# A transformer pair on eight cores: first norm and turn of x by halves, another order of the loads, an earlier warm-up

## What was changed

It does five things. (1) TensorE waits only for the plain identity before it warms up, and for the rounded copy `ident_r` behind it. (2) `normc` and `turn` of x go by halves; the second half's eviction to `hT` is VectorE's, and a projection waits for the half that it reads. (3) The rows of biases and gains lie 128 times in memory, one copy for each partition, where one copy was broadcast by the DMA. (4) The causal masks are loaded and copied behind the last split of expert weights, and the weights of the second attention behind the moves of the keys. (5) The context's load stands ahead of the first weights, and the transpose of the plain context (`turn ctx1`) stands behind `normb caq 0`.

```diff
 ORDER = """
-    resid 0 0; resid 0 1; norma sa; normb sa; normc sa; turn sa; maskr; norma ctx; normb ctx; turn ctx1; kproj 0 0 0;
-    kproj 0 0 1; qproj 0 0 0; qproj 0 0 1; qproj 0 1 1; qproj 0 1 0; kproj 0 1 0; max 0 0 0 0; kproj 0 1 1; vproj 0;
...
+    resid 0 0; resid 0 1; norma sa; normb sa; normc sa 0; normc sa 1; turn sa 0; norma ctx; turn sa 1; normb ctx;
+    kproj 0 0 0; kproj 0 0 1; qproj 0 0 0; qproj 0 0 1; qproj 0 1 1; qproj 0 1 0; kproj 0 1 0; max 0 0 0 0;
+    kproj 0 1 1; watt 1; vproj 0; max 0 0 0 0 *5; max 0 0 0 1; max 0 0 1 1; max 0 0 0 0 *2; max 0 0 0 1;
...
-    norma caq 0; av 0 1 0; normb caq 0; turn ctx; mt 0 1 1 0; wsplit; unit 0 1 0; max 0 1 1 1; unit 0 1 0;
+    norma caq 0; av 0 1 0; normb caq 0; turn ctx1; turn ctx; mt 0 1 1 0; wsplit; unit 0 1 0; max 0 1 1 1; unit 0 1 0;
...
-    fc2 0 0; turn moe 1; fc2 0 0; fc1 0 0; gbias 0 0; wsplit; fc2 0 0 *3; fc1 0 0; route 0 1; rgate 0 1; fc1 0 1;
+    fc2 0 0; turn moe 1; fc2 0 0; fc1 0 0; gbias 0 0; wsplit; maskr; fc2 0 0 *3; fc1 0 0; route 0 1; rgate 0 1;
@@ sync
             sp.dma_start(x[:, :, :], x_in).then_inc(x_loaded, 16)
             sp.dma_start(cols[:, :], cols_in).then_inc(consts_loaded, 16)
+            sp.dma_start(ctx_x[:, 0, :], ctx_in).then_inc(ctx_loaded, 16)
             sp.dma_start(watt[0][:, 0:W_V], watt_in[0, :, 0:W_V]).then_inc(watt_loaded[0][0], 16)
-            sp.dma_start(ctx_x[:, 0, :], ctx_in).then_inc(ctx_loaded, 16)
             sp.dma_start(watt[0][:, W_V:WATT], watt_in[0, :, W_V:WATT]).then_inc(watt_loaded[0][1], 16)
-            sp.dma_start(rows[:, :, :], rows_in.unsqueeze(0).to_broadcast([128, NROW, 128])).then_inc(rows_loaded, 16)
-            for i in range(2):
-                sp.dma_start(w_raw[i][:, :], mask_in[:, i, :]).then_inc(mask_loaded, 16)
-            for part, c in enumerate((slice(0, W_V), slice(W_V, WATT))):
-                sp.dma_start(watt[1][:, c], watt_in[1, :, c]).then_inc(watt_loaded[1][part], 16)
+            sp.dma_start(rows[:, :, :], rows_in).then_inc(rows_loaded, 16)
...
-                    if e == 0:
-
-                        sp.wait_ge(masks_ready, 3)
...
+                elif s[0] == "maskr":
+
+                    sp.wait_ge(w_split, 2 * E)
+                    for i in range(2):
+                        sp.dma_start(w_raw[i][:, :], mask_in[:, i, :]).then_inc(mask_loaded, 16)
                 elif s[0] == "watt":
                     a = s[1]
-                    for h in range(HALVES):
-                        wait_written(sp, ("oproj", a - 2, h))
+                    if a >= 2:
+                        for h in range(HALVES):
+                            wait_written(sp, ("oproj", a - 2, h))
@@ gpsimd
-            pool.wait_ge(xhat_ready, ORD["normc", "sa"] + 1)
+            pool.wait_ge(xhat_ready, ORD["normc", "sa", HALVES - 1] + 1)
@@ scalar
+                if s == ("turn", "sa", 1):
+                    continue
@@ tensor
-            pe.wait_ge(ident_ready, 2)
+            pe.wait_ge(ident_ready, 1)
             for _ in range(WARM_UP):
                 pe.matmul(ps_o[:, 0:128], ident[:, :], ident[:, :], start=True, stop=True)
+            pe.wait_ge(ident_ready, 2)
...
-                    wait_done(pe, ("turn", "sa") if a == 0 else ("turn", "x1", kh))
+                    wait_done(pe, ("turn", "sa", kh) if a == 0 else ("turn", "x1", kh))
@@ vector
+                if s == ("turn", "sa", 1):
+
+                    c, ln = token_columns(tiles_of(s[1:])), COL_LN + 2 * LN_SA
+                    wait_written(dve, s)
+                    dve.tensor_scalar(hT[:, c], bank_of(s)[:, 0:c.stop - c.start], col(ln), col(ln + 1), ALU.mult,
+                                      ALU.add).then_inc(done[RING[s] % BANKS], 1)
```

More of the change, by code:

```diff
@@ L107 @@
 ORDER = """
-    resid 0 0; resid 0 1; norma sa; normb sa; normc sa; turn sa; maskr; norma ctx; normb ctx; turn ctx1; kproj 0 0 0;
-    kproj 0 0 1; qproj 0 0 0; qproj 0 0 1; qproj 0 1 1; qproj 0 1 0; kproj 0 1 0; max 0 0 0 0; kproj 0 1 1; vproj 0;
-    max 0 0 0 0 *5; max 0 0 0 1; max 0 0 1 1; max 0 0 0 0 *2; max 0 0 0 1; mcols 0 0 0 0; max 0 0 0 1 *2; wsplit;
-    max 0 0 1 0; mt 0 0 0 0; max 0 0 0 1 *2; max 0 0 1 0; unit 0 0 0; max 0 0 0 1; max 0 0 1 0; unit 0 0 0;
-    max 0 0 0 1; max 0 0 1 1; wsplit; unit 0 0 0; mcols 0 0 0 1; max 0 0 1 0 *2; av 0 0 0; mt 0 0 0 1; max 0 0 1 0;
@@ L113 @@
[L113 to L117, removed]
@@ L118 @@
-    max 0 1 1 1 *2; mt 0 1 0 0; av 0 0 1; max 0 1 1 0 *2; unit 0 1 0; unit 0 0 1; max 0 1 0 1 *2; max 0 1 1 1;
-    av 0 0 1; otr 0 0 0; unit 0 0 1; max 0 1 1 0; max 0 1 0 1; unit 0 1 0; max 0 1 0 1; max 0 1 1 0; wsplit;
-    unit 0 1 0; mcols 0 1 0 1; av 0 0 1; max 0 1 1 0; oev 0 0 1; unit 0 1 0; otr 0 0 1; mt 0 1 0 1; av 0 1 0;
+    resid 0 0; resid 0 1; norma sa; normb sa; normc sa 0; normc sa 1; turn sa 0; norma ctx; turn sa 1; normb ctx;
+    kproj 0 0 0; kproj 0 0 1; qproj 0 0 0; qproj 0 0 1; qproj 0 1 1; qproj 0 1 0; kproj 0 1 0; max 0 0 0 0;
@@ new lines @@
+    kproj 0 1 1; watt 1; vproj 0; max 0 0 0 0 *5; max 0 0 0 1; max 0 0 1 1; max 0 0 0 0 *2; max 0 0 0 1;
+    mcols 0 0 0 0; max 0 0 0 1 *2; wsplit; max 0 0 1 0; mt 0 0 0 0; max 0 0 0 1 *2; max 0 0 1 0; unit 0 0 0;
+    max 0 0 0 1; max 0 0 1 0; unit 0 0 0; max 0 0 0 1; max 0 0 1 1; wsplit; unit 0 0 0; mcols 0 0 0 1;
+    max 0 0 1 0 *2; av 0 0 0; mt 0 0 0 1; max 0 0 1 0; unit 0 0 0; max 0 0 1 0; unit 0 0 0; max 0 0 1 0; max 0 0 1 1;
+    unit 0 0 0; max 0 1 0 0; max 0 0 1 1; mcols 0 0 1 0; unit 0 0 0; max 0 1 0 1; av 0 0 0; mt 0 0 1 0; max 0 1 0 1;
@@ new lines @@
+    max 0 0 1 1; unit 0 0 0; unit 0 0 1; max 0 0 1 1; max 0 1 0 1; max 0 0 1 1; av 0 0 0; max 0 0 1 1; max 0 1 0 0;
+    unit 0 0 1; max 0 1 0 0; unit 0 0 1; max 0 1 0 1; mcols 0 0 1 1; max 0 1 0 0; av 0 0 0; oev 0 0 0; max 0 1 0 0;
+    unit 0 0 1; mt 0 0 1 1; max 0 1 0 0 *2; normc ctx; unit 0 0 1; max 0 1 0 0; max 0 1 1 0; mcols 0 1 0 0; av 0 0 1;
+    unit 0 0 1; max 0 1 1 1 *2; mt 0 1 0 0; av 0 0 1; max 0 1 1 0 *2; unit 0 1 0; unit 0 0 1; max 0 1 0 1 *2;
+    max 0 1 1 1; av 0 0 1; otr 0 0 0; unit 0 0 1; max 0 1 1 0; max 0 1 0 1; unit 0 1 0; max 0 1 0 1; max 0 1 1 0;
@@ L121 @@
+    wsplit; unit 0 1 0; mcols 0 1 0 1; av 0 0 1; max 0 1 1 0; oev 0 0 1; unit 0 1 0; otr 0 0 1; mt 0 1 0 1; av 0 1 0;
     max 0 1 1 0; aturn 0 0; max 0 1 1 0; mcols 0 1 1 0; unit 0 1 0; oproj 0 0; max 0 1 1 1; resid 1 0; unit 0 1 0;
-    norma caq 0; av 0 1 0; normb caq 0; turn ctx; mt 0 1 1 0; wsplit; unit 0 1 0; max 0 1 1 1; unit 0 1 0;
+    norma caq 0; av 0 1 0; normb caq 0; turn ctx1; turn ctx; mt 0 1 1 0; wsplit; unit 0 1 0; max 0 1 1 1; unit 0 1 0;
     normc caq 0; ckproj 0; av 0 1 0; unit 0 1 1 *2; max 0 1 1 1; turn caq 0; av 0 1 0; max 0 1 1 1 *2; mcols 0 1 1 1;
@@ L132 @@
     aturn 1 1; qzero; fc1 0 0; gturn 0 0; wsplit; oproj 1 1; norma moe 1; normb moe 1; fc1 0 0; normc moe 1; fc1 0 0;
-    fc2 0 0; turn moe 1; fc2 0 0; fc1 0 0; gbias 0 0; wsplit; fc2 0 0 *3; fc1 0 0; route 0 1; rgate 0 1; fc1 0 1;
-    fc2 0 0 *2; fc2 0 1; turn x1 0; watt 3; resid 2 0; fc1 0 1; qproj 2 0 0; kproj 2 0 0; fc1 0 1; fc2 0 1; fc1 0 1;
-    fc2 0 1 *2; wload; max 2 0 0 *2; fc1 0 1; max 2 0 0; fc1 0 1; max 2 0 0; gturn 0 1; fc2 0 1; qproj 2 0 1;
-    fc1 0 1; max 2 0 0; fc1 0 1; fc2 0 1 *2; max 2 0 0; fc2 0 1; gbias 0 1; max 2 0 0 *2; turn x1 1; kproj 2 1 0;
@@ new lines @@
+    fc1 0 1; fc2 0 0 *2; fc2 0 1; turn x1 0; watt 3; resid 2 0; fc1 0 1; qproj 2 0 0; kproj 2 0 0; fc1 0 1; fc2 0 1;
+    fc1 0 1; fc2 0 1 *2; wload; max 2 0 0 *2; fc1 0 1; max 2 0 0; fc1 0 1; max 2 0 0; gturn 0 1; fc2 0 1;
+    qproj 2 0 1; fc1 0 1; max 2 0 0; fc1 0 1; fc2 0 1 *2; max 2 0 0; fc2 0 1; gbias 0 1; max 2 0 0 *2; turn x1 1;
+    kproj 2 1 0; wload; kproj 2 0 1; kproj 2 1 1; max 2 0 1; max 2 0 0 *2; max 2 0 1; max 2 0 0; max 2 0 1 *2;
+    max 2 0 0 *4; max 2 0 1; max 2 0 0; max 2 0 1; mcols 2 0 0; wload; max 2 0 1 *2; mt 2 0 0; max 2 0 1 *3; wload;
@@ new lines @@
+    unit 2 0 0; max 2 0 1 *3; unit 2 0 0; max 2 0 1 *2; mcols 2 0 1; vproj 2; unit 2 0 0; wload; mt 2 0 1;
+    unit 2 0 0; av 2 0 0; unit 2 0 1 *2; wload; av 2 0 0; oev 2 0 0; unit 2 0 1 *2; ckproj 1; av 2 0 1 *2; wload *2;
+    oev 2 0 1; otr 2 0 1; cvproj 1; otr 2 0 0; fill 4; aturn 2 0; fill 3; oproj 2 0; norma ln1; normb ln1; normc ln1;
+    resid 3 0; fill 20; turn ln1; fill 4; qproj 3 0 0; fill 10; max 3 0 0 *2; mcols 3 0 0; fill 7; mt 3 0 0;
+    qproj 3 0 1; unit 3 0 0 *2; fill 4; max 3 0 1 *2; mcols 3 0 1; av 3 0 0; oev 3 0 0; fill 2; mt 3 0 1; fill 3;
@@ L147 @@
+    unit 3 0 1 *2; fill 5; av 3 0 1; oev 3 0 1; otr 3 0 0; otr 3 0 1; fill 4; aturn 3 0; fill 3; oproj 3 0;
+    norma ln2; normb ln2; normc ln2; resid 4 0; fill 20; turn ln2; fill 4; route 1 0; rsoft 1 0; fc1 1 0 *2;
+    rgate 1 0; fc1 1 0 *2; fc2 1 0 *2; fc1 1 0 *2; fc2 1 0; fc1 1 0; gturn 1 0; fc2 1 0 *2; gbias 1 0; fc1 1 0;
+    fc2 1 0 *3; norma ln3; normb ln3; final
 """
@@ L331, in tiles_of @@
         def tiles_of(n):
-            if n[0] in ("caq", "moe", "x1"):
```

(17 more changed lines are left out.)

## The computation

```python
q = _ln(latents, sa_ln_g, sa_ln_b)
x = latents + _mha(q, q, sa_in_w, sa_in_b, sa_out_w, sa_out_b)
qc = _ln(x, ca_q_ln_g, ca_q_ln_b)
kv = _ln(tokens, ca_kv_ln_g, ca_kv_ln_b)
x = x + _mha(qc, kv, ca_in_w, ca_in_b, ca_out_w, ca_out_b)
return _fuse_moe(x, moe_ln_g, moe_ln_b, router_w, router_b, e_fc1_w, e_fc1_b, e_fc2_w, e_fc2_b)
...
x = _layernorm(x + _attn(x, x, x, sa_wq, sa_bq, sa_wk, sa_bk, sa_wv, sa_bv, sa_wo, sa_bo, True), ln1_g, ln1_b)
x = _layernorm(x + _attn(x, encoder_output, encoder_output, ca_wq, ca_bq, ca_wk, ca_bk, ca_wv, ca_bv, ca_wo, ca_bo, False), ln2_g, ln2_b)
x = _layernorm(x + _moe(x, router_w, router_b, e_w1, e_b1, e_w2, e_b2), ln3_g, ln3_b)
```

## Where the time went without the edit

| what | value |
|---|---|
| time, median of 3 runs | 256.65 us (254.43 to 268.63) |
| the profiled execution's own time | 256.07 us |
| span of the profiled execution, core 4 | 254.0 us |
| spans of the 8 cores | 248.9, 250.3, 253.5, 251.3, 254.0, 251.8, 252.2, 251.0 us |
| granted clock of the 8 cores | 0.961, 0.951, 0.929, 0.944, 0.929, 0.944, 0.938, 0.942 |
| busy: PE, DVE, ACT, POOL | 226.1, 158.5, 124.2, 44.9 us |
| PE busy in 0 to 3, 3 to 9.5, 9.5 to 15, 15 to 20 us | 0.00, 6.38, 4.61, 4.38 us |
| DVE busy in 15 to 20, 20 to 24, 24 to 28, 28 to 32 us | 4.86, 3.96, 4.00, 3.96 us |
| granted clock in 20 to 24, 24 to 32, 32 to 36, 36 to 95, 95 to 120 us | 0.95, 0.50, 0.77, 1.00, 0.66 |
| DMA share in 3 to 9.5, 9.5 to 15 us | 0.94, 0.87 |
| first statistics of the context, which waited for its load | 9.08 us |
| keys' move to `k_m`: first DMA issue, first score matmul | 15.00, 17.61 us |

### One profiled run, no edit

The page is one execution under the profiler, slowest core; times in us unless marked ns, Lnnn a source line. Parts: engine busy times, 40 slices in busy tenths (PEclk is TensorE's granted clock), DMA queues, the critical chain, the costliest instruction groups (busy, mean ns, idle before and its releaser), DMA issues. The chain is left out here.

```text
span 254.0 us, 4905 instructions; the slowest of 8 cores (248.9 to 254.0 us)
## 1 busy us (share of the span) xinstructions
PE 226.1 (89%) x1784; PEld 186.2 (73%) x1784; DVE 158.5 (62%) x509; ACT 124.2 (49%) x247; POOL 44.9 (18%) x67
## 2 busy tenths in 40 slices
PE   5897899999999978879999999999888988787991
PEld 5873477667757645567999999999677668666991
DVE  5389999999887574856262536365696333535225
ACT  3391057657678563157682247371703752325750
POOL 3792520000435040015003000000000034001000
PEclk9998589999999995776999999999977999999998
DMA  6964750000020053000030022645300000000000
GB/s 139 270 171 99 218 182 0 3 1 3 3 83 1 3 182 87 0 3 0 4 103 4 10 72 95 169 112 135 73 3 0 0 3 0 3 0 5 0 0 10
DMA packets 7391, 14.28 MB, mean 56 GB/s; under 512 B 883, under 2 KB 1736, under 8 KB 7368
## 3 DMA queue, kind: packets, MB, share of 16 engines
q1 hardware_dynamic: 7368, 13.97, 20.0%
HBM read 12.86 MB, written 0.07 MB: 51 GB/s over the span
## 5 line engine op out<-in xcount | busy, mean ns | idle before, releaser
L571 ACT ACTIVATE P<-ps_sc 128x1024 f32<-128x1024 f32 (+2 forms) x46 | 43.5, 985 | 44.4 <-PE ps_sc L775 32.2
L1030 DVE TENSOR_REDUCE m_raw<-ps_ring 128x1 f32<-128x512 f32 (+1 forms) x96 | 53.0, 595 | 7.3 <-PE ps_ring L713 4.0
L581 ACT ACTIVATE P<-ps_sc,cols 128x256 f32<-128x256 f32 (+1 forms) x96 | 33.8, 444 | 23.2 <-PE ps_sc L880 18.5
L893 PE MATMUL ps_ring<-w,P 128*128 128x128 f32 x320 | 38.3, 275 | 0.0
L893 PEld LDWEIGHTS ps_ring<-w,P 128*128 128x128 f32 x320 | 36.9, 192 | 0.3
L703 PE MATMUL ps_ring<-k_m,q 128*128 128x512 f32 x64 | 27.1, 499 | 1.8 <-DMA k_m<-k_st 0.5
L1174 DVE SCALAR_TENSOR_TENSOR x<-ps_ring,comb,x 128x128 f32<-128x128 f32 x39 | 12.2, 347 | 23.8 <-PE ps_ring L893 23.8
L528 ACT ACTIVATE hi_part<-ps_ring,cols 128x256 fp32r<-128x256 f32 (+2 forms) x40 | 17.5, 524 | 10.4 <-PE ps_ring L663 9.3
L775 PE MATMUL ps_sc<-q,k_m 128*128 128x256 f32 x128 | 21.2, 294 | 0.5 <-DVE q L1065 0.5
L775 PEld LDWEIGHTS ps_sc<-q,k_m 128*128 128x128 f32 x128 | 19.2, 197 | 3.2 <-DVE q L1065 1.1
L805 PE MATMUL ps_of<-P,v_aug 128*32 128x256 f32 (+1 forms) x384 | 21.2, 348 | 0.0
(11 more groups left out here) (163 smaller groups left out, 387.2 us busy)
## 6 DMA issues: line engine op xcount, KB each, us to landing
w<-in_w SPq DMA_DIRECT2D x24, 256.0 KB, 3.6
watt<-in_watt SPq DMA_DIRECT2D x4, 512.0 KB, 5.0
w_raw<-in_w SPq DMA_DIRECT2D x8, 256.0 KB, 3.5
k_m<-k_st SPq DMA_DIRECT2D x8, 128.0 KB, 2.4
rows<-in_rows SPq DMA_DIRECT2D x1, 896.0 KB, 9.6
watt<-in_watt SPq DMA_DIRECT2D x4, 128.0 KB, 5.2
w_raw<-in_mask SPq DMA_DIRECT2D x2, 256.0 KB, 9.5
x<-in_x SPq DMA_DIRECT2D x1, 256.0 KB, 3.4
```

The costliest lines, as they stand in the source:

```text
L571: act.activation(P[t % PRING][0:p, :, 0:w], ps_sc[t % 2][0:p, :, 0:w], ACT.Exp, scale=float(HD) ** -0.5, **hidden_keys).then_inc(wide_done, 1)
L581: ins = act.activation(dst, src, ACT.Gelu, bias=col(COL_B1 + (L * E + e) * NC + c))
L893: ins = pe.matmul(bank[:, i * 128:(i + 1) * 128], hidden(P[t % PRING], L, c)[:, i * 128:(i + 1) * 128], w, start=c == 0, stop=c == NC - 1)
L1030: dve.tensor_reduce(raw[:, t, g, j:j + 1], bank[:, 0:S if a == 0 else S // HALVES], AX.X, ALU.max).then_inc(bank_done, 1)
```

## A guess before measuring

A TensorE chain was taken to bound the start, then VectorE the first attention. Warm-up 1.4 us and halves 0.3 and 0.4 give 2.1, less about 0.3 back: 1.8 off 256.65, so 254.8 us, range 251.0 to 258.0.

## Measured

Change in run time: -1.4%.

The changed kernel takes 252.13 us (median of 19 runs, 250.58 to 265.31) against 256.01 us of the kernel before (19 runs, 253.36 to 268.63). The ratio is 0.9861, 95% interval 0.9840 to 0.9882: 1.4% faster, or 3.6 us. In a few executions the cores of one die run at a lower clock, whatever the kernel (265.31 us is one); the ratios and the means over runs leave such executions out. The profiled execution took 252.48 us; its cores span 250.2, 246.0, 249.8, 250.7, 250.2, 247.3, 248.3 and 250.2 us, where they had 248.9 to 254.0.

The account below looks back on a forecast made before the run.

Parts of the forecast that it names:

- The warm-up holds up the transposes, not the norm: Start, TensorE: normalized x is ready at 7.83 us, but its transposes start at 9.31, in the warm-up's last moments.
- The warm-up keeps its 6.35 us: Start, TensorE: begun at about 1.55 us, it ends at about 7.9, its length as before, moving the transposes some 1.4 us.
- Norm and transposes by halves give 0.7 us and take back 0.3: Before the first key projection: two transposes fewer (0.3 us), half an eviction (0.4); VectorE's half eviction costs about 0.3 back.
- The late masks, the late weights and the rows' layout are worth nothing: Loads: masks are first read 25 us after the last split; weights and rows free little that anything waits for.
- As all engines follow the same list it should reach the end: From start to end of kernel: the net gain of about 1.8 us at the start should carry through.
- The clock as the way to a slower time: Slowest core: another stretch at the lower clock level, 5 us less the 1.8, would end at about 260 us.

## Looking back

### Why the prediction had the direction and half of the size

The prediction said 254.8 us, 1.8 us less than before. The kernel took 252.1 us, 3.6 us less by the ratio of 0.9861. The main cause of the gain is the earlier first key projection, 11.18 to 9.57 us over the eight cores, with what that did to TensorE's clock much later. With the warm-up made eight products longer, so that this projection starts at 11.30 us, and nothing else of the change undone, the kernel took 255.44 us, ratio 0.9998: the whole gain was gone. In the kept traces the clock read 0.50 for about 17 us of the stretch from 90 to 205 us before, 12 us after the change, and 17 us again with the longer warm-up (means over eight cores).

- **The warm-up holds up the transposes, not the norm: right.** With the early warm-up alone the kernel took 252.85 us against 255.61, ratio 0.9915 (0.9878 to 0.9952). The transposes moved from 9.62 to 8.19 us.
- **The warm-up keeps its 6.35 us: off.** Over the eight cores it took 6.66 us before and 7.09 after. Each product takes two passes. From one pass to the next it is 0.213 us at first and 0.112 us later, and the change comes at 6.0 to 8.8 us on the cores of before, at 4.9 to 7.6 after. A start 1.61 us sooner moved that by 0.70 us only. So the transposes came 1.18 us sooner, where 1.4 was said. The Trainium skill says of this, in "TensorE: Matmul & The Clock Gate", Part 1: "the default state is throttled, and activity releases the throttle". The trace agrees: the warm-up begins at the slow rate, 0.213 us, and ends at the fast one, 0.112 us, near the ratio of the two levels, 1.2 and 2.4 GHz.
- **Norm and transposes by halves give 0.7 us and take back 0.3: right in the sum, by luck.** From the transposes to the first projection it took 1.56 us before and 1.13 after, 0.43 us less. But two transposes fewer gave 0.22 us, where 0.3 was said, and the half eviction 0.21, where 0.4 was said: an eviction of half the columns takes 0.56 us and not half of 0.78. Nothing was taken back ahead of this projection. The sum of the start was 1.61 us, where 1.8 was said.
- **The late masks, the late weights and the rows' layout are worth nothing: right.** With these alone the kernel took 255.18 us against 255.61, ratio 0.9993 (0.9960 to 1.0027), although the DMA share in 9.5 to 15 us fell from 0.87 to 0.10.
- **"As all engines follow the same list it should reach the end": this step failed.** It took a shift at the start to reach the end one for one, and put what the clock would do at nothing in the sum. Event by event, 1.61 us at the first projection are 1.42 us at 65 us and 2.54 us at the end. Of the growth, 0.26 us comes at 78 us, where VectorE's splits of the queries for the second attention are delayed less. The rest comes where the clock is low: 0.25 at 95 to 125 us and 0.61 at 185 to 199. With nothing changed but the warm-up's length, 1.73 us at the start were worth 3.07 us over all cores and 3.47 on the slowest.
- **The clock as the way to a slower time: the right thing, the other sign.** The prediction let it cost 5 us on one core and left it out of the sum. Over the runs the mean clock rose from 0.947 to 0.953. From core to core of one kernel, 0.01 less of clock goes with a longer span, by 0.9 us in the changed kernel and by 1.3 us in the kernel before.

How the 3.3 us between 253.53 and 250.23 us, the means of the slowest core, come together: 1.61 us are the start, and 0.26 us the smaller delay on VectorE at 78 us. Another 0.89 us is what is left of the mean over all cores (251.25 to 248.49 is 2.76); the clock's 0.006 at 0.9 to 1.3 us for each 0.01 is an estimate of 0.5 to 0.8 of it. The mean clock can't be all there is to it: with the early warm-up alone the mean over all cores fell by 1.74 us for 1.31 us at the start, and the clock moved by 0.001 only. The last 0.54 us is that the slowest core stands 1.74 us above the mean and no longer 2.28. The slowest is a core with much low clock: before, 34 of 48 runs had one with a clock under 0.935, and after the change 3 of 17.

Three starts of the changed kernel, by the length or place of the warm-up alone, are on record: the first projection at 9.57, 10.54 and 11.30 us gave 252.13, 253.91 and 255.44 us, so a microsecond at the start went with about 2 us of time. The mean clock was 0.953, 0.952 and 0.943, so only the second of these steps shows in it.

The start is not the only handle on this clock. The kernel before with two tiny VectorE copies at an idle time kept its start (11.24 us) and took 253.34 us against 255.81, ratio 0.9900 (0.9869 to 0.9931). With the norm and the transposes by halves alone the start gave 0.35 us and the time 1.25. These small shifts went with a clock of 0.951 and 0.952, where 0.947 was before. The copies' gain does not come on top of the rest: the changed kernel with the longer warm-up has the same smaller delay on VectorE at 78 us and gained nothing. What decides in each case how long the lower level lasts is open. It is only seen that TensorE had been waiting before it fell. On core 4 of the kernel before it was busy 2.88 of 4 us in 20 to 24 us, and then the clock was 0.50 until 32 us; it was busy 3.53 of 5 us in 90 to 95, and then the clock was 0.53 until 100; it was busy 2.76 of 4 us in 180 to 184, and then the clock was 0.57 until 188.

### What to carry to other kernels

- Where a kernel on eight cores has stretches at a lower granted clock, do not take a microsecond at the start for a microsecond at the end. Read each core's low stretches first and widen the range to both sides: here 1.6 us at the start came with 3.6 us at the end.
- Before such a gain is put down to a part of a change, run the change with its start moved back, and the old kernel with an instruction or two of padding. Here the one took the whole gain away, and the other gave 2.5 us to a kernel whose start had not moved.
- Compare means over all cores, not the slowest of one trace with the slowest of the other: that pair showed 0.76 us at the first projection, the eight cores 1.61.

### What the runs showed of the hardware

The granted clock in the profile read 1.00 while the warm-up ran at half rate. This is the warm-up line of the changed kernel on core 1, with the passes in brackets, per stretch of 2 us:

```profile
1.50:3.50 2.00, 1.99 (x9) 1.99 (x10) 1.00 0.97 219
3.50:5.50 2.00, 2.00 (x14) 2.00 (x14) 1.00 0.61 194
5.50:7.50 2.00, 2.00 (x20) 2.00 (x20) 1.00 1.00 300
```

and on core 3:

```profile
3.50:5.50 2.00, 2.00 (x11) 2.00 (x11) 1.00 0.54 135
5.50:7.50 2.00, 2.00 (x12) 2.00 (x11) 1.00 1.04 332
```

Nine to twelve passes in 2 us at first and 20 later, with the same 1.00 in the clock's column. The count of passes shows the slow start; the clock's column does not. The Trainium skill, in "TensorE: Matmul & The Clock Gate", Seeing it yourself, warns that the recorded clock events have been seen to be unreliable; this case's rows bear that out for the first 7 us.

Two copies of one column each, in an idle time of VectorE, changed the time of a 255 us kernel by 1.0% and moved a delay of some tenths of a microsecond from one VectorE instruction to its neighbour 75 us later. What that delay is was not tried.
